# One decoder layer on one core: value weights multiplied by the output weights, shared units for the row maxima, later expert loads, and value products of cross-attention two steps behind the scores

### What is the reference?

```python
def attn(x, W_qkv, b_qkv, W_out, b_out):          # 2048 rows, D = 256, one head
    q, k, v = jnp.split(x @ W_qkv + b_qkv, 3, axis=-1)
    attn = softmax(q @ k.T / 16)
    return (attn @ v) @ W_out + b_out
def xattn(query, key, value, Wq, Wk, Wv, Wo):     # 16 heads of 16, 1601 context rows
    ...
    scores = where(causal, q @ k.T / 4, -1e9)
    return (softmax(scores) @ v) @ Wo.T
def ffn(x, ...):                                  # shared expert + top 2 of 8 routed experts + x
    ...
x = x + attn(layernorm(x), ...)
x = x + xattn(layernorm(x), ctx, ctx, ...)
x = ffn(layernorm(x), ...)
```

### Which lines change?

Four things change. The value weights are multiplied by W_out once, at the start (v W_out = x (W_v W_out)), and the value bias goes through W_out into the output bias, so the loop of self-attention ends in one addition to the residual. Units of at most 256 keys of several heads share one PSUM bank and one reduction. The second half of the first group's queries and the first two expert loads are issued behind the first row of maxima. The value products of cross-attention stand two steps behind the scores, not one.

```diff
+BEHIND = 2
...
+def max_units(c):
+    units = []
+    for i in range(TPC * c, TPC * (c + 1)):
+        keys = min(P * (i + 1), S_CTX)
+        parts = [(k, min(CH, keys - k)) for k in range(0, keys, CH)]
+        units += [(i, (h,), k, w) for h in range(GH) for k, w in parts if 2 * w > CH]
+        for k, w in parts:
+            if 2 * w <= CH:
+                each = min(GH, CH // w)
+                units += [(i, tuple(range(h, h + each)), k, w) for h in range(0, GH, each)]
+    return units
+UNITS = [max_units(c) for c in range(NC)]
...
+        _, heads, _, w = UNITS[CHUNKS[x[1]][1]][x[2]]
+        return len(heads) * w + 64
...
+            if place == 2 and step - BEHIND - 1 in LAST_OF:
+                entries.append(("out", STEPS[step - BEHIND - 1][0]))
...
+                        v.tensor_copy(bv[:], m.b_qk[:, 2 * KC:3 * KC, None].to_broadcast([P, KC, P])).then_inc(s_bv, 1)
+                    if c == 2:
+                        v.wait_ge(s_wvh, 1)
+                        v.tensor_tensor(whl[:, 1, :, 2 * D:], p_v[:, KC:2 * KC, :], whl[:, 0, :, 2 * D:],
+                                        ALU.subtract).then_inc(s_wvl, 1)
+                        v.wait_ge(s_bo, 1)
+                        v.tensor_tensor(m.b_rows[:], p_v[:, 0, :], m.b_rows[:], ALU.add).then_inc(s_br, 1)
                 rows(NC - 1)
-                v.wait_ge(m.s_w, 16 * m.EARLY)
                 for c in range(NC):
                     low(c)
...
                 a.wait_ge(m.s_w, 16 * m.EARLY)
-                a.copy(whl[:, 0], m.w_qkv[:]).then_inc(s_wh, 1)
+                a.copy(whl[:, 0, :, 0:2 * D], m.w_qkv[:, :, 0:2 * D]).then_inc(s_wh, 1)
+                a.wait_ge(s_wt, 1)
+                a.copy(wvT[:], p_v[:, 0:KC, :]).then_inc(s_wT, 1)
                 copy_xnT(0)
+                a.wait_ge(s_wv, 1)
+                a.copy(whl[:, 0, :, 2 * D:], p_v[:, KC:2 * KC, :]).then_inc(s_wvh, 1)
...
 
+                def value_weights():
+                    pe.wait_ge(s_wT, 1)
+                    for o in range(KC):
+                        for k in range(KC):
+                            last = pe.matmul(p_v[:, KC + o, :], wvT[:, k, o * P:(o + 1) * P], m.w_out[:, k, :],
+                                             start=(k == 0), stop=(k == KC - 1))
+                    last.then_inc(s_wv, 1)
+                    pe.wait_ge(s_bv, 1)
+                    for k in range(KC):
+                        last = pe.matmul(p_v[:, 0, :], bv[:, k, :], m.w_out[:, k, :],
+                                         start=(k == 0), stop=(k == KC - 1))
+                    last.then_inc(s_bo, 1)
...
+                pe.wait_ge(m.s_w, 16 * m.EARLY)
+                for k in range(KC):
+                    for o in range(KC):
+                        last = pe.transpose(p_v[:, k, o * P:(o + 1) * P],
+                                            m.w_qkv[:, o, 2 * D + k * P:2 * D + (k + 1) * P], m.ident[:])
+                last.then_inc(s_wt, 1)
                 transposes(0)
+                value_weights()
                 pe.wait_ge(s_wl, 1)
...
+                        pe.wait_ge(s_wvl, 1)
+                        pe.wait_ge(s_br, 1)
                     for j in range(TPC):
                         for i, (wp, xp, k) in enumerate(products):
...
+                        pe.wait_ge(s_add, i + 1)
                     for b in range(TPC):
                         kt = g * TPC + b
                         for n, (a, w) in enumerate(PASSES):
...
                         values(i, g)
-                def context_T(i):
-                    pe.wait_ge(s_ctx, 1 + i + 1)
-                    pe.wait_ge(s_add, i + 1)
-                    for k in range(KC):
-                        last = pe.transpose(p_y[:, 0, k * P:(k + 1) * P], ctx_n[:, k * P:(k + 1) * P], m.ident[:])
-                    last.then_inc(s_ct, 1)
-                def project(i):
-                    pe.wait_ge(s_ctT, i + 1)
-                    for k in range(KC):
-                        last = pe.matmul(p_y[:, 1, :], ctxT[:, k, :], m.w_out[:, k, :],
-                                         start=(k == 0), stop=(k == KC - 1))
-                    last.then_inc(s_y, 1)
...
                 transposes(NT - 1, 0)
-                context_T(NT - 2)
                 weigh(NT - 1)
-                project(NT - 2)
-                context_T(NT - 1)
-                project(NT - 1)
 
             @block.vector
             def _(v):
                 v.sem_inc(s_split, NC)
-                v.sem_inc(s_ctx, 1)
...
+                def add(i):
+                    xs = m.x_res[:, ds(i * D, D)]
                     v.wait_ge(s_pv, NC + i * NC + NC)
-                    v.wait_ge(s_ct, i + 1)
-                    v.scalar_tensor_tensor(out=ctx_n[:], in0=p_o[:], scalar=rsum[:], in1=m.b_rows[:, 0:D],
-                                           op0=ALU.mult, op1=ALU.add).then_inc(s_ctx, 1)
+                    v.scalar_tensor_tensor(out=xs, in0=p_o[:], scalar=rsum[:], in1=xs,
+                                           op0=ALU.mult, op1=ALU.add).then_inc(s_add, 1)
 
                 def row_sums(i):
...
                 row_sums(1)
                 with v.Fori(2, NT) as i:
                     maxima(i)
                     split(i)
                     v.wait_ge(s_rs, i)
-                    normalise(i - 1)
-                    v.wait_ge(s_ctx, i + 1)
...
                         if g == 0 and c == NC // 2:
                             pe.wait_ge(m.s_tail, 16 * len(Q_PARTS))
                     diag = k0 <= i * P < k0 + w
-                    last = pe.matmul(bank[:, 0:w], qs[0:STACK, g % 2, h * T + i * P:h * T + (i + 1) * P],
-                                     ks[0:STACK, g % 2, h * KT + k0:h * KT + k0 + w], start=True, stop=not diag)
-                    if diag:
-                        last = pe.matmul(bank[:, i * P - k0:w], m.identb[:], m.mask[:, 0:w - (i * P - k0)],
-                                         start=False, stop=True)
+                    for n, h in enumerate(heads):
+                        last = pe.matmul(bank[:, n * w:(n + 1) * w], qs[0:STACK, g % 2, h * T + i * P:h * T + (i + 1) * P],
+                                         ks[0:STACK, g % 2, h * KT + k0:h * KT + k0 + w], start=True, stop=not diag)
+                        if diag:
+                            last = pe.matmul(bank[:, n * w + i * P - k0:(n + 1) * w], m.identb[:],
+                                             m.mask[:, 0:w - (i * P - k0)], start=False, stop=True)
                     return last
 
...
                     for pair in range(2):
                         if n < NSTEP:
                             transposed_scores(n, pair)
                         ring(n, pair)
-                    if 1 <= n <= NSTEP:
-                        values(n - 1)
+                    if BEHIND <= n < NSTEP + BEHIND:
+                        values(n - BEHIND)
                     ring(n, 2)
 
             @block.scalar
...
-                        copy_sums(rho - 1)
+                    if n - BEHIND in LAST_OF:
+                        copy_sums(LAST_OF.index(n - BEHIND))
                 copy_sums(NG * NC - 1)
 
             @block.gpsimd
...
-                        v.reduce_max(mx_part[:, h * TPC + i % TPC, k0 // CH:k0 // CH + 1], bank[:, 0:w],
-                                     AX_X).then_inc(s_taken, 1)
+                        first, nh = heads[0] * TPC + i % TPC, len(heads)
+                        v.reduce_max(mx_part[:, first:first + (nh - 1) * TPC + 1:TPC, k0 // CH],
+                                     bank[:, 0:nh * w].rearrange("p (h w) -> p h w", w=w), AX_X).then_inc(s_taken, 1)
                         if u == len(UNITS[c]) - 1:
                             v.wait_ge(s_taken, e + 1)
...
                     sp.wait_ge(m.s_parts[r], 16 * NC)
-                query_stack(sp, m, 0, T // 2, T, m.s_tail)
-                load_half(0)
-                load_half(1)
...
                         rows(n)
+                        if n == 0:
+                            query_stack(sp, m, 0, T // 2, T, m.s_tail)
+                            load_half(0)
+                            load_half(1)
                         for h in range(halves_before(n - 1), halves_before(n)):
                             store_half(h)
...
         m.s_w, m.s_later = sem("qkv_weights_in"), sem("later_inputs_in")
-        m.EARLY, m.LATER = 4, 6
+        m.EARLY, m.LATER = 4, 5
         with ExitStack() as st:
...
-                    sp.dma_start(b_qk[:], b_qkv[0:2 * D].rearrange("(m p) -> p m", p=P),
+                    sp.dma_start(b_qk[:], b_qkv.rearrange("(m p) -> p m", p=P),
                                  allow_slow_non_contiguous=True).then_inc(m.s_w, 16)
-                    sp.dma_start(b_rows[:, 0:D], b_qkv[2 * D:3 * D].rearrange("(a n) -> a n", a=1).to_broadcast([P, D])
+                    sp.dma_start(w_out[:], W_out.rearrange("(k p) n -> p k n", p=P)).then_inc(m.s_w, 16)
```

(94 more changed lines are left out.)

### What does the profiler show before the change?

How to read it: one execution, slowest core, us unless ns; L and a number is a source line. 1 busy time by engine, 2 the same in 40 slices (tenths; PEclk the granted TensorE clock), 3 DMA queues, 4 the chain that set the end, 5 groups by cost and what they waited for, 6 DMA issues and landing times. The chain is left out here.

```text
span 1175.9 us, 24995 instructions
## 1 busy us (share of the span) xinstructions
PE 1078.0 (92%) x9238; PEld 680.9 (58%) x9258; DVE 791.4 (67%) x1684; ACT 504.9 (43%) x702; POOL 257.0 (22%) x192
## 2 busy tenths in 40 slices
PE   3789999998967999999999999998899999999993
PEld 1547677776632323333333333226898899999993
DVE  5656666664768888888888888704765555555565
ACT  1345455554420456666666666682312222222220
POOL 2200000000400242234425223402364000000046
PEclk9899999999985799999999999998799999999997
DMA  6040000000177724491854442011382767676635
GB/s 208 1 158 18 0 0 0 0 0 1 54 156 175 99 73 141 148 132 39 288 69 102 144 145 72 24 50 72 147 316 93 255 225 233 239 240 224 227 92 153
DMA packets 63261, 141.47 MB, mean 120 GB/s; under 512 B 7453, under 2 KB 46686, under 8 KB 54750
## 3 DMA queue, kind: packets, MB, share of 16 engines
q1 hardware_dynamic: 60126, 132.22, 37.8%
q0 software_dynamic: 3072, 8.39, 2.2%
HBM read 97.99 MB, written 42.60 MB: 120 GB/s over the span
## 5 line engine op out<-in xcount | busy, mean ns | idle before, releaser
L860 DVE TENSOR_REDUCE mx_part<-p_ring 128x1 f32<-128x512 f32 (+4 forms) x640 | 334.0, 578 | 51.3 <-PE p_ring L763 32.5
L818 ACT ACTIVATE pw<-p_st 128x1024 f32<-128x1024 f32 (+4 forms) x296 | 258.2, 919 | 167.6 <-PE p_st L734 166.7
L763 PE MATMUL p_ring<-ks,qs 96*128 96x512 bf16 (+4 forms) x640 | 202.1, 357 | 20.8 <-DMA qs<-q_parts 12.6
L763 PEld LDWEIGHTS p_ring<-ks,qs 96*128 96x128 bf16 x640 | 59.1, 98 | 189.5 <-DVE mx_part L860 139.8
L734 PE MATMUL p_st<-qs,ks 98*128 98x512 bf16 (+4 forms) x592 | 159.2, 356 | 1.8 <-ACT pw L818 1.1
L751 PE MATMUL p_acc<-pw,vg 128*32 128x512 f32 (+4 forms) x1184 | 143.0, 555 | 2.6 <-POOL pw L846 2.0
L1466 ACT ACTIVATE h<-p_h 128x512 f32<-128x512 f32 x90 | 53.8, 597 | 200.1 <-PE p_h L1062 200.1
L1062 PE MATMUL p_h<-xT,w_up 128*128 128x128 bf16 x1872 | 111.0, 219 | 1.1 <-DMA w_up<-w_img 0.8
L1062 PEld LDWEIGHTS p_h<-xT,w_up 128*128 128x128 bf16 x1872 | 106.4, 98 | 4.2 <-issue 1.9
L1075 PE MATMUL p_y<-w_sb,xhl 128*128 x936 | 108.7, 273 | 0.0
L454 ACT COPY ppT<-p_pt 128x1024 bf16<-128x1024 bf16 x64 | 64.8, 1013 | 88.2 <-PE p_pt L319 84.1
(11 more groups left out here) (159 smaller groups left out, 1348.0 us busy)
## 6 DMA issues: line engine op xcount, KB each, us to landing
w_up<-w_img SPq DMA_DIRECT2D x39, 1024.0 KB, 5.2
w_img<-w_shared SPq DMA_DIRECT2D x18, 1024.0 KB, 5.0
xhl<-in_L_ffn_routed_up SPq DMA_DIRECT2D x8, 1024.0 KB, 7.7
xhl<-in_L_ffn_routed_down SPq DMA_DIRECT2D x8, 1024.0 KB, 8.6
w_sb<-w_img SPq DMA_DIRECT2D x8, 1024.0 KB, 13.2
xb<-x_slots SPq DMA_DIRECT2D x45, 128.0 KB, 4.9
x_slots<-zeros SPq DMA_DIRECT2D x39, 128.0 KB, 1.8
ks<-k_parts SPq DMA_DIRECT2D x24, 208.0 KB, 7.4
```

The costliest lines, as they stand in the source:

```text
L763: last = pe.matmul(bank[:, 0:w], qs[0:STACK, g % 2, h * T + i * P:h * T + (i + 1) * P], ks[0:STACK, g % 2, h * KT + k0:h * KT + k0 + w], s ...
L818: a.activation(pw[0:keys[j], n % PRING, 2 * pair:2 * pair + 2, off:CH], p_st[0:keys[j], pair, :, off:CH], ACT.Exp, scale=1.0 / 4.0).then_i ...
L860: v.reduce_max(mx_part[:, h * TPC + i % TPC, k0 // CH:k0 // CH + 1], bank[:, 0:w], AX_X).then_inc(s_taken, 1)
```

### How fast was the old version?

| stretch, us | PE busy | DVE busy | ACT busy | granted PE clock |
|---|---|---|---|---|
| 0 to 30 | 9.96 | 15.78 | 6.22 | 1.00 |
| 150 to 180 (self-attention) | 29.89 | 18.95 | 17.40 | 1.00 |
| 270 to 300 | 25.64 | 13.58 | 14.09 | 0.94 |
| 350 to 400 (cross-attention begins) | 38.13 | 40.24 | 7.46 | 0.59 |
| 450 to 500 | 49.82 | 43.46 | 32.91 | 1.00 |
| 750 to 800 (its units are done) | 43.27 | 9.37 | 37.07 | 0.98 |

### Faster or slower?

Change in run time: -2.5%.

The changed kernel takes 1143.38 us, the median of four runs (1141.78 to 1146.56), against 1172.42 us before: a ratio of 0.9747, with a 95% interval of 0.9718 to 0.9777, or 29 us less. Its profiled execution took 1146.56 us with a span of 1144.6 us. Both profiled executions lie above their medians, so the differences between the two traces add up to 31 us and not to 29.

What follows compares the result with a forecast made beforehand. The prediction took TensorE to bound self-attention and, mostly, cross-attention. Its terms, 16 (loop) + 3 (its end) - 3 (start) + 4 (shared units) + 4 (two steps behind), gave 24 us less: 1148 us, range 1137 to 1160.

Steps and rivals of the forecast that it cites:

- The way to slower that it named: Cross-attention: shared units hold a bank, late query halves stall the ring; 25 us or more back, 1178 us; slower 0.04.
- The loop, 16 us: Self-attention loop: two float32 transposes and the W_out product go, about 1.1 us per pass over 15 passes, 16 us.
- its end, 3 us: End of self-attention: one addition replaces addition, transposes, copy, product and addition before the next phase, worth 3 us.
- The start, 3 us to pay: Ahead of the first projection: four transposes, six float32 matmuls and two hand-overs through ScalarE cost about 3 us.
- The shared units, 4 us: Cross-attention: 108 of 640 maxima units go; VectorE saves 16 us, of which 4 us pays, where VectorE leads.
- one unit's fixed cost at 150 ns: Cross-attention maxima on VectorE: units of 128 and 512 keys cost 283 and 685 ns, so about 150 ns is fixed.
- most of it lies off the path: Cross-attention: most of VectorE's 16 us saving gains nothing, as PE is busy 49.82 of 50 us and VectorE waits 36.
- Two steps behind, 4 us: Cross-attention value products: their waits of 6.8 us for ScalarE and 3.7 for GpSimd fall by perhaps half, 4 us.
- The later loads move little: The later loads were said to move little; no time was given for them in the sum.

### Why was the prediction right, and where its terms were not?

**The outcome.** The prediction was 1148 us, in a range of 1137 to 1160; the kernel took 1143.4, against 1172.4 before. The main cause is the one that it named, the output product taken out of the TensorE-bound loop of self-attention: with the multiplied weights alone the kernel took 1158.05 us against 1173.1, 15 of the 29 us. The second cause, sized at under half of its worth, is the sharing of narrow units: with units of one head put back, the kernel took 1154.59 us, 11.2 over the change. That the total came out near the forecast is in part luck: 7 us too little for the shared units and 3 us for a start that cost nothing stand against 4 us, for value products two steps behind, that did not come. The way to slower that it named, shared units and late query halves stalling the ring in the first group, did not show: that group took 87.7 us, and 93.1 before.

**The loop, 16 us, and its end, 3 us: right.** The prediction took 1.1 us per pass for the two transposes and the product. Their busy time adds up to 1.41 us per pass (3.4 and 9.3 us in nine passes); taking less than that, because pieces overlap, was an estimate, and it came out. The additions after each pass stand 13.3 us apart before (157.87 and 171.20 us) and 12.25 after (153.43 and 165.68), so a pass lost 1.08 us. PE is busy 29.89 of 30 us in mid-loop before and 29.84 after, and no other engine became the bound. At the end, 4.3 us lay between the last value products' end and the next phase's first matmul; now it is 0.9. The lead at that place is 19.0 us.

**The start, 3 us to pay: wrong, 0.1 measured.** The prediction added the new float32 work ahead of the first projection to the time. The first projection matmuls started only 1.5 us later, since 2.45 us of the new work fell into a wait of TensorE for VectorE. The kernel before:

```profile
22.00 7.57 PE L255 MATMUL p_qk<-xnT,w_qkv_hl 128*128 128x512 bf16 x24 [2.45 <-DVE xnT L180]
...
29.41 1.04 PE L242 MATMUL p_t<-ident,xn 128*128 128x128 f32 x8
```

and after:

```profile
19.11 3.62 PE L287 MATMUL p_v<-w_out,w_v_T 128*128 128x256 f32 x8
...
22.53 1.11 PE L292 MATMUL p_v<-w_out,b_v_cols 128*128 128x256 f32 x4
...
23.47 5.34 PE L312 MATMUL p_qk<-xnT,w_qkv_hl 128*128 128x512 bf16 x24
...
28.65 1.04 PE L278 MATMUL p_t<-ident,xn 128*128 128x128 f32 x8
```

But the 24 matmuls took 5.34 us instead of 7.57, since PE had worked through the 4.4 us ahead of them, and the following transposes came 0.8 us earlier than before. The engine's slow start fell on the new work instead of the old: its first eight float32 matmuls took 631 ns each, the next four of the same shape 400. The granted clock reads 1.00 in both stretches, so it is the durations that show this. The lead of 0.8 us was not kept: a later projection starts only when VectorE has its input ready, at 39.64 us before and 40.32 after, with TensorE idle for 6.57 and 8.01 us ahead of it. By the last chunk the kernels are level.

**The shared units, 4 us: right in kind, 11.2 measured.** Two sub-steps failed, in opposite directions. The prediction priced one unit's fixed cost at 150 ns, from mean durations of 283 and 685 ns. Back to back, instructions overlap: over one group, the maxima's busy time went from 83.9 us in 160 units before to 81.8 in 133 after, 78 ns a unit; from the 83.6 us of the changed kernel with units of one head put back it is 67 ns. The Trainium skill, in Vector Engine (DVE) Microarchitecture Reference, § 5.2 Measured stream behaviour on trn2, gives about 75 ns per instruction after queue overlap, measured on integer streams; the traces agree with their 67 and 78.

The other sub-step was "most of it lies off the path, since PE is busy 49.82 of 50 us". With units of one head, PE is busy 100.11 of the 101.36 us of a group; with VectorE's reading of the wide units halved the group took 98.45, and PE was busy all of it. So 2.9 us per group hung on VectorE while PE looked 99% busy. TensorE hands the units to VectorE through a ring of three PSUM banks. It leaves the ring for 1 us in each step for the value products, and VectorE runs dry. In the timeline of the kernel before:

```profile
538.24 1.07 PE L751 MATMUL p_acc<-pw,vg 128*32 128x512 f32 x8
...
539.24 0.42 PE L763 MATMUL p_ring<-ks,qs 96*128 96x512 bf16 x2
...
539.66 2.62 DVE L860 TENSOR_REDUCE mx_part<-p_ring 128x1 f32<-128x512 f32 x5 [0.50 <-PE p_ring L763]
```

VectorE waits 0.50 us for the next unit. Over a whole group these waits hardly change; it is VectorE's own work that shrinks, and with it TensorE's wait for a free bank. The maxima of one group, and TensorE's weight loads ahead of the units, with units of one head put back:

```profile
L880 DVE TENSOR_REDUCE mx_part<-p_ring 128x1 f32<-128x512 f32 (+4 forms) x160 | 83.6, 577 | 12.9 <-PE p_ring L782 9.1 <-PE p_ring L785 2.8
...
L782 PEld LDWEIGHTS p_ring<-ks,qs 96*128 96x128 bf16 x160 | 14.5, 96 | 41.8 <-DVE mx_part L880 33.0 <-DVE ctx L901 0.8 <-issue 0.2
```

and in the changed kernel:

```profile
L879 DVE TENSOR_REDUCE mx_part<-p_ring 128x1 f32<-128x512 f32 (+4 forms) x133 | 81.8, 665 | 12.5 <-PE p_ring L781 7.8 <-PE p_ring L784 4.0
...
L781 PEld LDWEIGHTS p_ring<-ks,qs 96*128 96x128 bf16 x160 | 14.2, 96 | 35.6 <-DVE mx_part L879 23.2 <-DVE neg L891 1.7 <-issue 1.4
```

VectorE's waits ahead of the maxima go from 12.9 to 12.5 us, and its busy time over all its work from 88.1 to 86.1, which is 2.0 of the 2.3 us by which the group shortens. The weight loads waited 33.0 us for VectorE to free a bank and wait 23.2 now. The Trainium skill says in Perfetto Trace Analysis, § Identifying the Most-Contended Engine, that a busy share of matmuls does not tell how close TensorE is to its limit; these two groups agree. With shared units the same test gains only 0.8 us per group, so the change took most of this coupling away. Three steady groups make 7.0 of the 11.2 us and the first group 2.9, in which VectorE is busy 82 of 88 us; 1.4 us stood there before the first unit.

**Two steps behind, 4 us: wrong, nothing measured.** The prediction took perhaps half of the value products' waits of 6.8 us for ScalarE and 3.7 for GpSimd as gained; half would be 5.3 us, not 4. With the value products one step behind again the kernel took 1143.26 us, as the change does with 1143.38. Its weight loads for these products, over the whole of cross-attention:

```profile
L768 PEld LDWEIGHTS p_acc<-pw,vg 128*32 128x32 f32 x1152 | 22.7, 108 | 47.2 <-issue 42.3 <-POOL pw L864 3.9 <-ACT pw L836 0.5
```

So the wait for ScalarE is gone without the second step, and the second step takes the one for GpSimd from 3.9 to 1.2 us. But the idle time before these weight loads is 46.4 us in the change and was 41.3 in the kernel before, and most of it is now put down to no wait that the profile shows. A wait that TensorE no longer has there is not time that the loop no longer takes.

**The later loads move little: open.** Between the kernel with the multiplied weights alone (1158.05 us) and that with the later loads and the two steps added (1154.59) lie 3.5 us; the intervals of the two ratios, 0.9825 to 0.9892 and 0.9799 to 0.9866, overlap. In the traces 2.3 us lie in the first group (92.9 us against 90.6) and 0.45 us in each steady group (101.8 against 101.4), so with units of one head the second step may have been worth a little. Neither part was tried alone there.

**Not foreseen: 1.8 us in the cross projection.** Its first four products ran more slowly before:

```profile
292.68 3.68 PE L639 MATMUL p_m<-rT,w_x 128*128 128x512 f32 x4 [1.10 <-ACT rT L570]
```

than after:

```profile
273.66 1.98 PE L656 MATMUL p_m<-rT,w_x 128*128 128x512 f32 x4 [1.10 <-ACT rT L587]
```

The granted clock was 0.82 over the first 9.5 us of that phase before and 1.00 after. In the 4.3 us ahead of the phase TensorE had stood idle for 1.85 us, in three waits; now it stands idle there once, for 0.91 us.

**Not foreseen: some 5 us given back in the profiled executions.** The lead of 36.3 us shrinks to 31.2. The scatter of the rows to the experts ended later after its start: 32 sends of 1079 ns each, 1004 before. The group of these sends before:

```profile
L1162 POOL DMA_INDIRECT x_slots<-xhl,slot_idx x32 | 32.1, 1004 | 26.3 <-DVE slot_idx L1271 16.8 <-issue 9.4
```

and after:

```profile
L1182 POOL DMA_INDIRECT x_slots<-xhl,slot_idx x32 | 34.5, 1079 | 26.2 <-DVE slot_idx L1291 16.8 <-issue 9.5
```

Before, PE was then idle for 1.25 us ahead of the routed experts:

```profile
904.96 0.61 PE L1408 MATMUL p_x<-identb,xb 128*128 128x128 bf16 x8 [1.25 <-PEq L1133]
...
905.86 2.85 PE L1062 MATMUL p_h<-xT,w_up 128*128 128x128 bf16 x48 [0.30 <-DVE xT L1478]
```

and after, for 2.49 us:

```profile
870.92 0.61 PE L1428 MATMUL p_x<-identb,xb 128*128 128x128 bf16 x8 [2.49 <-PEq L1153]
...
871.82 4.48 PE L1082 MATMUL p_h<-xT,w_up 128*128 128x128 bf16 x48 [0.30 <-DVE xT L1498]
```

The first block then runs its 48 matmuls in 4.48 us instead of 2.85, at a mean granted clock of 0.86 up to the third block instead of 1.00, and the third block waits 2.01 us for its weights instead of 0.80. From the shared expert's first transposes to the third routed block the kernel before took 74.58 us and the change 79.69. The kernel with the multiplied weights alone took 77.28 us, so the loss does not come from the cross-attention parts alone. The six other kernels that were run, alike in these phases, took 75.0 to 78.2 us, so part of the 5 us can be scatter between executions. Why the sends take longer was not tried.

### What carries over to other kernels?

A product by a constant matrix that stands behind a loop's last matmul can often move into the weights in front of it; where the loop is bound by that engine, the gain is the time that the removed matmuls occupy per pass (here 1.08 us, less than their 1.41 us of busy time), times the passes. Where two engines pass a short ring of buffers between them, a busy share of 99% on one does not mean that the other is off the path: halve the other's work in an experiment and see whether the period falls. Price a small instruction by what the busy time of its group loses when some go, not by its mean duration.

### What did the runs show of the hardware?

The clock of TensorE came back late when cross-attention began, and at different times. TensorE had waited 12.2 us (units of one head put back) and 12.6 us (the kernel before) for a transfer ahead of the first unit. In successive stretches of 4 us, counted from the reduction that ends the first group's second chunk, the granted clock read 0.50, 0.81 and then 1.00 with units of one head put back, and 0.50, 0.50, 0.55 and then 1.00 in the kernel before. Here 0.50 is the lower level, 1.2 GHz, and 1.00 the upper, 2.4 GHz. In the two stretches at 0.50 of the kernel before, PE was busy for 3.16 and 3.85 us.

Ahead of the routed experts TensorE stood idle for 1.25 us in three of the eight traces, and the 48 matmuls of the first block then took 2.85 us, at a granted clock of 1.00. In the other five it stood idle for 1.75 to 2.50 us, and they took 4.48 us.

A float32 burst of under 5 us ahead of the first projection cost the kernel nothing by the end of that phase. It filled a wait of 2.45 us, and the projection's first 24 matmuls, which had paid for the slow start until then, took 5.34 us behind it instead of 7.57.
